# Expert outputs scattered by adding into one DRAM row per token

## The edit

The array `y_dram` has one row per token, plus 128 rows for slots without a token. SyncE sets all of it to the bias after the weights are loaded; every scatter adds into it (`compute_op=ADD`). A block's scatters wait until those of the block before have landed. The destination is copied as a float ahead, and cast to an integer directly before the scatter, so the gates and destinations of a later block no longer wait for a landing. The closing pass loads one row per token, without a sum. Block 1's slots are transposed right behind block 0's, into the second half of the same bank, and in the singles the transposes of the next unit stand ahead of the outputs of the one before. VectorE's gate step has no bias, and ScalarE's load and halving of the bias are gone.

```diff
-ROWS_OUT = TOPK * T
-NO_ROW = float(ROWS_OUT + 1)
+ROWS_OUT = T + P
+def scatters_other(b, i):
+    if not isinstance(b, int):
+        return b if i == 0 else b + 1
+    return sum(units(a) for a in range(1 - i, b, 2))
...
-        y_in = [part(w_raw, TPC * TOPK * D).rearrange("p (t c d) -> p t c d", t=TPC, c=TOPK)
-                for _ in range(CH)]
+        res = [part(w_raw, TPC * D).rearrange("p (t d) -> p t d", t=TPC) for _ in range(CH)]
...
-        first_slots_ps = bankB[:, 0, :].rearrange("p (k n) -> p k n", k=KD)
+        first_slots_ps = [bankB[:, i, :].rearrange("p (k n) -> p k n", k=KD) for i in range(2)]
...
             with sp.Fori(3, W_CHUNKS) as c:
                 load_w(c)
+            for t in range(0, NT, 2 * TPC):
+                sp.dma_start(y_v[:, t:t + 2 * TPC, :], bias.unsqueeze(1).to_broadcast([P, 2 * TPC, D]))\
+                  .then_inc(y_started, 16)
+            sp.dma_start(y_v[:, NT, :], bias).then_inc(y_started, 16)
...
-                sp.dma_start(y_in[c], y_v[:, c * TPC:(c + 1) * TPC, :, :]).then_inc(y_loaded[c], 16)
+                sp.dma_start(res[c], y_v[:, c * TPC:(c + 1) * TPC, :]).then_inc(y_loaded[c], 16)
...
                 if not first:
                     pool.wait_ge(y_sb, b - 1)
-                    pool.wait_ge(y_scattered[i], 16 * scatters_before(b, i))
...
-                pool.tensor_tensor(dest_f[i][:, :], slot_in[i][:, :, D + 3], is_first[i][:, :], ALU.subtract)\
-                    .then_inc(pool_step, 1)
...
-                pool.tensor_copy(dest[i][:, :], dest_f[i][:, :]).then_inc(meta_ready, 1)
+                pool.tensor_copy(dest_f[i][:, :], slot_in[i][:, :, D + 3]).then_inc(meta_ready, 1)
...
                 pool.wait_ge(y_sb, b + 1)
+                if first:
+                    pool.wait_ge(y_started, 16 * (NT // (2 * TPC) + 1))
+                else:
+                    pool.wait_ge(y_scattered[1 - i], 16 * scatters_other(b, i))
...
+                    pool.tensor_copy(dest[i][:, :], dest_f[i][:, :]).then_inc(dest_ready, 1)
+                    pool.wait_ge(dest_ready, b + 1)
...
                     pool.indirect_dma_start(
                         out=y_dram, out_offset=bass.IndirectOffsetOnAxis(to, 0),
-                        in_=ys[i][:, s, :], in_offset=None,
-                        bounds_check=ROWS_OUT - 1, oob_is_err=False).then_inc(y_scattered[i], 16)
+                        in_=ys[i][:, s, :], in_offset=None, bounds_check=ROWS_OUT - 1,
+                        oob_is_err=True, compute_op=ALU.add).then_inc(y_scattered[i], 16)
...
                     high_slots(0, 0, True)
+                    high_slots(1, 1, True)
...
-            act.dma_start(half_bias, bias).then_inc(bias_loaded, 16)
...
             split_p(CH)
-            high_slots(1, 1, True)
-            act.wait_ge(bias_loaded, 16)
-            act.activation(half_bias, half_bias, ACT.Copy, scale=0.5).then_inc(bias_halved, 1)
...
-                act.wait_ge(moe_sum, c + 1)
+                act.wait_ge(y_loaded[c], 16)
                 act.activation(res[c], res[c], ACT.Silu).then_inc(moe_silu, 1)
...
-                    last = dve.scalar_tensor_tensor(ys[i][:, s, :], bankC[:, i, s * D:s * D + D],
-                                                    gates[:, s:s + 1], half_bias,
-                                                    ALU.mult, ALU.add)
+                    last = dve.tensor_scalar(ys[i][:, s, :], bankC[:, i, s * D:s * D + D],
+                                             gates[:, s:s + 1], None, ALU.mult)
...
             low_slots(0, 0)
+            low_slots(1, 1)
             half(0, 0, 0)
...
-                gate_y(b - 1, 1 - i, False)
                 if n < SINGLES - 1:
                     low_slots(b + 1, 1 - i)
+                gate_y(b - 1, 1 - i, False)
...
-            def sum_y(c):
-                dve.wait_ge(y_loaded[c], 16)
-                dve.tensor_tensor(res[c], y_in[c][:, :, 0, :], y_in[c][:, :, 1, :], ALU.add)\
-                   .then_inc(moe_sum, 1)
...
                 transpose_slots(0, 0, True)
+                transpose_slots(1, 1, True)
...
                 transpose_z(CH)
+                pe.wait_ge(slot_lo_ready, 2)
                 hidden(0, 0, 1, off, True)
-                pe.wait_ge(w_ready, KD * CH)
-                transpose_slots(1, 1, True)
                 off = weights_at(1)
-                pe.wait_ge(slot_lo_ready, 2)
                 hidden(1, 1, 0, off, False)
                 project_out(CH)
+                pe.wait_ge(w_ready, KD * CH)
                 transpose_slots(2, 0, False)
...
                 row_hidden(n, i, off)
-                outputs(b - 1, 1 - i, off_before, False)
                 if n < SINGLES - 1:
                     transpose_slots(b + 1, 1 - i, False)
+                outputs(b - 1, 1 - i, off_before, False)
```

More of the change, by code:

```diff
@@ L160, in build @@
         ys = [part(rows_raw, SB * D).rearrange("p (s d) -> p s d", d=D) for _ in range(2)]
-        half_bias = part(rows_raw, D)
         is_first, gate_c, dest_f = [[part(rows_raw, SB) for _ in range(2)] for _ in range(3)]
@@ L164, in build @@
         one_in = part(rows_raw, SINGLES * META).rearrange("p (n r) -> p n r", r=META)
-        one_first, one_gate, one_dest_f = [part(rows_raw, SINGLES) for _ in range(3)]
+        one_first, one_gate = [part(rows_raw, SINGLES) for _ in range(2)]
         one_dest = part(rows_raw, SINGLES).bitcast(I32)
         one_spare = part(rows_raw, SINGLES)
+        behind_cast = part(rows_raw, 2)
         assert at[0] <= NT * ROW
         at[0] = 0
-        y_in = [part(w_raw, TPC * TOPK * D).rearrange("p (t c d) -> p t c d", t=TPC, c=TOPK)
-                for _ in range(CH)]
+        res = [part(w_raw, TPC * D).rearrange("p (t d) -> p t d", t=TPC) for _ in range(CH)]
         x_late = part(w_raw, (CH - X_EARLY) * TPC * D).rearrange("p (t d) -> p t d", d=D)
         assert at[0] <= E * EW
-        res = [a[:, :, 0, :] for a in y_in]
         def x_of(c):
@@ L244, in flat @@
             return a.rearrange("p m n -> p (m n)")
-        first_slots_ps = bankB[:, 0, :].rearrange("p (k n) -> p k n", k=KD)
+        first_slots_ps = [bankB[:, i, :].rearrange("p (k n) -> p k n", k=KD) for i in range(2)]
         def slots_ps_of(b, i):
-            return first_slots_ps if isinstance(b, int) and b == 0 else slots_ps[i]
+            return first_slots_ps[i] if isinstance(b, int) and b < 2 else slots_ps[i]
         x_loaded = [sem(f"x_loaded{i}") for i in range(2)]
-        rt_loaded, wat_loaded, cols_loaded, bias_loaded = map(
-            sem, ("rt_loaded", "wat_loaded", "cols_loaded", "bias_loaded"))
+        rt_loaded, wat_loaded, cols_loaded, y_started = map(
+            sem, ("rt_loaded", "wat_loaded", "cols_loaded", "y_started"))
         wst_loaded = [sem(f"wst_loaded{i}") for i in range(STAGES)]
@@ L257, in build @@
         rt_hi, rt_split = sem("rt_hi"), sem("rt_split")
-        lam_th, lam_ready, bias_halved = sem("lam_th"), sem("lam_ready"), sem("bias_halved")
+        lam_th, lam_ready = sem("lam_th"), sem("lam_ready")
         wat_hi_ready, wat_lo_ready = sem("wat_hi_ready"), sem("wat_lo_ready")
@@ L281, in build @@
             sem, ("one_h_ps", "one_sil", "one_g", "one_gt_ps", "one_g_hi", "one_split"))
-        meta_ready, one_meta_loaded, one_meta_ready = map(
-            sem, ("meta_ready", "one_meta_loaded", "one_meta_ready"))
+        meta_ready, one_meta_loaded, one_meta_ready, dest_ready = map(
+            sem, ("meta_ready", "one_meta_loaded", "one_meta_ready", "dest_ready"))
         y_scattered = [sem(f"y_scattered{i}") for i in range(2)]
         y_loaded = [sem(f"y_loaded{c}") for c in range(CH)]
-        moe_sum, moe_silu, gated, dve_added = map(
-            sem, ("moe_sum", "moe_silu", "gated", "dve_added"))
+        moe_silu, gated, dve_added = map(sem, ("moe_silu", "gated", "dve_added"))
         stored = sem("stored")
@@ L291, in build @@
         out_v = out.rearrange("(t p) d -> p t d", p=P)
-        y_v = y_dram.rearrange("(t p c) d -> p t c d", p=P, c=TOPK)
+        y_v = y_dram.rearrange("(t p) d -> p t d", p=P)
         slots_v = slots_dram.rearrange("(n p) r -> p n r", p=P)
@@ L389, in _ @@
             step(pool.memset(fill32[:, :], 0.0))
-            step(pool.memset(fill32[:, D + META - 1:D + META], NO_ROW))
+            step(pool.iota(fill32[:, D + META - 1:D + META], [[1, 1]], base=T, channel_multiplier=1,
+                           allow_small_or_imprecise_dtypes=True))
             pool.nop().then_inc(consts, 1)
@@ L416, in _ @@
                       allow_small_or_imprecise_dtypes=True)
-            pool.iota(tok_row[:, :], [[2 * P, NT]], base=1, channel_multiplier=2,
+            pool.iota(tok_row[:, :], [[P, NT]], base=0, channel_multiplier=1,
                       allow_small_or_imprecise_dtypes=True)
@@ L476, in meta @@
                 pool.wait_ge(pool_step, b * 3 + n_meta + 2)
-                pool.tensor_tensor(gate_c[i][:, :], slot_in[i][:, :, D + 1], is_first[i][:, :], ALU.mult)
```

(38 more changed lines are left out.)

## The program it belongs to

```python
xn = layernorm(x)
s = recurrence(xn)              # q * states, layernorm, silu gate, @ Wo
logits = xn @ router.T
top_vals, top_idx = top_k(logits, 2)
gates = softmax(top_vals)
for each expert (wi, wo, g):    # 8 experts, wi (1024, 256), wo (256, 512)
    a, b = split(xn @ wi.T)
    acc += g[:, None] * (silu(a) * b @ wo.T)
out = x + s * silu(acc + bias)
```

## Where the time went without the edit

| what | value |
|---|---|
| median of 3 runs | 545.96 us (545.82 to 546.14) |
| the profiled execution's own time | 547.24 us |
| span of the profile | 545.5 us |
| PE, DVE, ACT, POOL busy | 437.3, 315.4, 215.7, 228.0 us |
| moved by DMA | 63.80 MB, mean 117 GB/s |
| scatters into `y_dram` | 71, first start 206.7, last start 503.9 us |
| landing of a block's last scatter, in the chain of waits | 2.41 us, typical |
| first load from `y_dram` issued | 506.4 us |

### One profiled run, no edit

One profiled execution on the slowest core, in us unless ns is written; L12 is line 12 of the kernel. 1 busy time (PEld: TensorE's weight loads), 2 busy tenths in 40 slices (PEclk: granted clock), 3 DMA queues, 4 the chain that ended last, 5 costly groups with the idle time before them and its releaser, 6 DMA issues.

```text
span 545.5 us, 12237 instructions
## 1 busy us (share of the span) xinstructions
PE 437.3 (80%) x3574; PEld 341.6 (63%) x3575; DVE 315.4 (58%) x595; ACT 215.7 (40%) x341; POOL 228.0 (42%) x493
## 2 busy tenths in 40 slices
PE   1866278598898699999899999999999999987000
PEld 1743135364555578888788888888888887654000
DVE  4890589898895424545445454454554544343297
ACT  4860236468664623333334233333332332232131
POOL 4717237678884204344434434444344344422000
PEclk9997599799999989999999999999999999999555
DMA  8802115797622121342321212112112121110897
GB/s 257 284 3 99 39 38 204 255 314 273 208 90 88 53 78 58 117 149 64 92 58 58 67 53 73 58 58 76 58 57 68 48 77 50 62 28 10 308 386 258
DMA packets 41829, 63.80 MB, mean 117 GB/s; under 512 B 5709, under 2 KB 30544, under 8 KB 41808
## 3 DMA queue, kind: packets, MB, share of 16 engines
q1 hardware_dynamic: 33520, 45.42, 26.6%
q0 software_dynamic: 6480, 16.92, 8.6%
q10 hardware_dynamic: 1808, 1.19, 0.7%
HBM read 40.02 MB, written 24.42 MB: 118 GB/s over the span
## 4 chain that ended last, share of the span: by engine, by line
issue 40%; POOL 21%; DMA 18%; DVE 7%; PE 6%; another core or an unknown queue 4%; POOLq 2%; ACT 2%; SPq 0%; DVEq 0%; ACTq 0%
DMA y_dram<-rows_raw 14%; POOL slots_dram L444 6%; POOL y_dram L510 3%; PE bankC L1065 2%; PE bankB L1065 2%; POOL stat L408 2%; DMA w_raw<-y_dram 2%; DMA w_raw<-x_in 2%; POOL rows_raw L481 1%; DVE w_raw L1040 1%; POOL spare L473 1%; POOL rows_raw L477 1%; POOL rows_raw L469 1%; POOL spare L507 1%
## 5 line engine op out<-in xcount | busy, mean ns | idle before, releaser
L1065 PE MATMUL bankC<-w_raw,rows_raw 128*128 x852 | 99.7, 273 | 1.5 <-DVE rows_raw L1027 1.5
L1065 PE MATMUL bankA<-rows_raw,w_raw 128*128 128x256 f16 x768 | 91.4, 277 | 5.7 <-DVE rows_raw L962 5.7
L1065 PEld LDWEIGHTS bankC<-w_raw,rows_raw 128*128 128x128 f16 x852 | 81.7, 98 | 15.8 <-issue 3.7
L1065 PE MATMUL bankB<-rows_raw,w_raw 128*128 128x256 f16 x768 | 89.1, 273 | 0.0
L444 POOL DMA_INDIRECT slots_dram<-rows_raw,pos_i x64 | 75.6, 1181 | 30.2 <-issue 20.1
L1065 PEld LDWEIGHTS bankA<-rows_raw,w_raw 128*128 x768 | 76.0, 99 | 16.1 <-issue 6.2
L510 POOL DMA_INDIRECT y_dram<-rows_raw x71 | 72.3, 1018 | 30.7 <-issue 30.7
L1065 PEld LDWEIGHTS bankB<-rows_raw,w_raw 128*128 x768 | 75.2, 98 | 8.3
L972 DVE TENSOR_TENSOR rows_raw<-rows_raw 128x512 f16<-128x512 f32 x64 | 44.3, 692 | 45.6 <-ACT rows_raw L657 45.6
L968 DVE SCALAR_TENSOR_TENSOR rows_raw<-rows_raw,bankA 128x512 f32<-128x512 f32 x32 | 22.0, 688 | 79.9 <-ACT rows_raw L652 79.9
L652 ACT ACTIVATE rows_raw<-bankA 128x512 f32<-128x512 f32 x32 | 19.1, 597 | 108.3 <-PE bankA L1065 78.3
(11 more groups left out here) (183 smaller groups left out, 653.7 us busy)
## 6 DMA issues: line engine op xcount, KB each, us to landing
work<-w_exp_in SPq DMA_DIRECT2D x24, 512.0 KB
rows_raw<-slots_dram SPq DMA_DIRECT2D x32, 260.0 KB
w_raw<-y_dram SPq DMA_DIRECT2D x8, 1024.0 KB, 13.3
w_raw<-x_in SPq DMA_DIRECT2D x9, 512.0 KB, 4.6
out<-w_raw SPq DMA_DIRECT2D x8, 512.0 KB, 4.2
work<-x_in SPq DMA_DIRECT2D x7, 512.0 KB
slots_dram<-fill SPq DMA_DIRECT2D x9, 260.0 KB
y_dram<-rows_raw POOLq DMA_INDIRECT x71
```

The source lines that it names most:

```text
L1065: last = pe.matmul(out_ap, lhsT, rhs, start=(n == 0), stop=(n == len(todo) - 1))
```

## A guess before measuring

TensorE was taken to bound the expert blocks, DMA and VectorE the last 39 us. Sum: 546.0 - 4.5 - 2.5 - 11 + 1.5 = 529.5 us, with 522 to 540 us eight times in ten.

## On the chip

The kernel now needs 2.8% less time.

| | before | after |
|---|---|---|
| median | 546.05 us (544.09 to 548.19, 10 runs) | 531.26 us (528.91 to 532.54, 10 runs) |
| the profiled execution's own time | 547.24 us | 528.56 us |
| span of the profile | 545.5 us | 526.8 us |

The ratio is 0.9724 (95% interval 0.9702 to 0.9745), so the change saves about 15.1 us of 546 (14.8 us by the two medians). The two profiles lie further apart, 18.7 us, and the first thing to do is to see why. Each span was cut into stretches at marks that both programs have: block 0's first hidden product, the first matmul of the last output projection, the hidden product of the first single, the end of the last output, the first load from `y_dram`.

A forecast was written before the change was run, and what follows sets the result against it.

The forecast's parts named there:

- The closing pass: End of the kernel, after the last scatter: loads halved and eight VectorE sums removed, counted as 11 us gained.
- the forecast's 26 us: Closing stretch after the change: 8.2 MB of loads and stores at the rate that moved 12.4 MB in 39 us.
- The first blocks: At block 1's first hidden products: 4.11 us idle and half pace go, up to 6.5 us, counted as 4.5 us.
- The singles: Single blocks: transposing before the outputs hides 0.48 us of waiting for the low half, six times, 2.5 us gained.
- Adding: Expert blocks' scatters: they must read their destination, but the round stays hidden and only the last landing shows, 1.5 us lost.
- Setting the array to the bias: Setting 4.1 MB of bias rows falls into a stretch with free DMA; it has no term in the sum.
- The way to a slower kernel that was named: Scatter rounds take 9.3 us instead of 8.4; 32 blocks cost 29 us, about 557 us; chance of slower 0.10.

## Afterwards

### Why the prediction was nearly right, and where it was not

The change saves 15.1 us by the ratio of the runs (531.26 us against 546.05 us by the medians; 529.5 us was forecast). The main cause is the closing pass: with one row per token instead of two it takes 27.7 us instead of 39.1 us, and the kernel before with that part alone ran at a ratio of 0.9813, about 10.2 us faster. The rest is two gains of some 6 us each (the first blocks, the cast at the scatter), 4.1 us on TensorE in the singles, and a price of about 12 us by the profiles for scatters that add. The total came out close by luck: a price that was put far too low and a gain that was not counted nearly cancelled.

- The closing pass, forecast at 11 us: 11.4 us by the profiles. The step from bytes to time held: DMA is busy for 0.90 of the pass before and 0.93 after, at 322 and 303 GB/s. The bytes were put slightly low: eight loads of 1,024 KB and eight stores of 512 KB are 12.6 MB and not 12.4 MB, and become 8.4 MB and not 8.2 MB, which moves the forecast's 26 us by 0.3 us at most.
- The first blocks, where block 1's slots are now transposed beside block 0's, forecast at 4.5 us: 5.65 us. With this part undone the stretch takes 15.96 us again and the kernel 6.6 us more. The mechanism was right, an idle wait of 4.1 us and half the clock behind it (a granted clock of 0.51, and 5.14 us for matmuls that take 2.78 us at 1.00). The size was a little low: more was set off for the output projection's new wait, 1.39 us in the profile, and the two conversions ahead than they cost.
- The singles, with the next unit's transposes ahead of the outputs, forecast at 2.5 us: TensorE gets through them in 36.96 us instead of 41.10 us, and undoing the order costs 2.7 us at the end of the tail. The number held, but not by the path that was named: TensorE no longer sets the end there, the scatters do. With the order undone TensorE is 4.4 us slower, and 2.3 of the 2.7 us are two landings that took longer than the others. Why they did is open, so the agreement with 2.5 us is luck. The guess made before that run, that undoing the order would cost under 1 us, fell as well.
- Adding, forecast at 1.5 us: this is the step that failed. A block's scatters wait for those of the block before, and this round was to stay hidden behind TensorE, so that only the last landing shows. Behind the last output, 10.83 us pass until the first load instead of 3.82 us. A single's scatter takes 4.6 us from issue to next issue, TensorE makes a single in 4.65 us, and so a chain that starts behind hardly catches up. The forecast looked at the pair blocks, where a round has 8.4 us, and not at the singles, where the whole round must fit into 4.65 us. In the pair blocks adding costs another 4.9 us. There the landings did stay hidden, but the issue was mis-sized: the forecast kept the 2.0 us that two writing scatters take, two adding ones take 3.2 us, and GpSimd prepares a later block's gates, and with them lets its slots be loaded, only behind that. This link is read from the traces; no run changed the length of the issue alone. With plain writes in place of the adding, and all waits kept, both costs are gone: the tail takes 4.01 us, the pair blocks 258.30 us, the kernel 10.9 us less by the ratios.
- What the forecast left out: casting the destination at the scatter takes a wait for landed rows out of the path to the next slots. The forecast counted nothing for it and took TensorE to bound the expert blocks; in 160 us of them TensorE was 159.46 us busy. That share hid it. In those 160 us TensorE ran 1,440 matmuls; with the cast alone it runs 1,468, the pair blocks take 258.54 us instead of 265.09 us, and the kernel before becomes 7.0 us faster (541.35 us). In the whole change the adding takes 4.9 us of this back, and the pair blocks seem to have gained only 1.9 us.
- Setting the array to the bias (4.3 MB; the forecast had 4.1 MB) was forecast to cost nothing. Block 0's first product starts at 180.3 to 181.7 us in the three variants of the changed kernel, which set the array too, and at 180.5 to 183.0 us in the kernel before and its two variants, which have none. No cost shows.
- The way to a slower kernel that was named, a round of 9.3 us per pair block, did not come: the pair blocks took 263.2 us with adding scatters and 265.1 us before.

Summed up against the forecast of 16.5 us: adding was put 10.4 us too low (11.9 us measured, 1.5 us forecast), and against that stand 6.6 us for the cast, which was missing, 1.6 us more on TensorE in the singles, 1.15 us more in the first blocks and 0.4 us more in the closing pass. That leaves 15.9 us; the stretches of the two profiles behind the start sum to 16.1 us, and the ratio of the runs says 15.1 us.

A scatter's record on GpSimd ends before its rows are there: 1.55 us of record, and the DMA that releases the next step comes 2.3 us later. The Trainium skill, Perfetto Trace Analysis, section "DMA Instruction — SWDGE (GPSIMD)", says that such a record ends when the descriptors have been made, not when the data has moved; this case's trace agrees. The cost of a chain of scatters is therefore issue plus landing, and only the first of the two stands in the profile's group of scatters.

The Trainium skill, DMA: Bandwidth & Descriptors, section "Rules for kernel authors", says that an accumulating DMA reads its destination and writes it later with nothing holding the bytes in between, and that one waits for the earlier DMA's semaphore. No run here took that wait away.

### What to carry to other kernels

When scatters are made to depend on each other, find the stage with the shortest period and put issue plus landing against that, not against the typical stage. Look also at what stands behind the scatter on its engine's queue: a longer issue delays that, even where no wait shows. A tensor engine that is 99.7% busy by the profile can still be slowed by late operands: count its instructions in a fixed window, compare the length of the stretch, and follow who releases the loads it waits for. A total that comes out right does not show that its terms are right; cut both spans at common marks, and set aside what differs ahead of the first edited instruction.

### What the runs showed of the hardware

- A scatter of 128 rows of 1 KB that adds took GpSimd about 1.6 us to issue (mean 1,595 ns); the same scatter as a plain write took 1.0 us. From the start of the last scatter to the first load behind it, 3.62 us passed with the adding and 2.69 us with the plain write. Waits and error flag were the same in both, so the difference comes from the adding alone.
- The adding scatters made three times as many packets for the same bytes (8,137 for 7.42 MB, against 2,784 for 7.61 MB) and took 27.9% of the DMA engines instead of 9.0%.
- In the four kernels that have it, a wait of 4.1 us in front of TensorE was followed by 24 matmuls at a granted clock of 0.50 to 0.53; they took 5.14 to 5.30 us, against 2.78 us without the wait.
- A stretch in which TensorE was 159.46 of 160 us busy ran 1,440 matmuls; in the kernel whose slots came late only twice, instead of 19 times, 160 us held 1,468.
